# The fourth layernorm's transpose: 32x32 blocks on VectorE and SBUF-to-SBUF DMAs instead of TensorE and ScalarE

## The edit

The rows of the fourth layernorm are no longer transposed by TensorE and copied by ScalarE. VectorE transposes them in 32x32 blocks into a new tile `z3_cut`, and SyncE issues 16 SBUF-to-SBUF DMAs for each unit (4x4 blocks of 32 partitions x 256 columns, 1 KB a row), which bring the blocks to their partitions in `tn`. The tokens of a unit have another order in `tn`, so the gate product reads `tn` with strides, and the arithmetic that turns a token's number into its row changes with it. The z3 turn in TensorE's order is gone; the rk turn takes over its waits for `misc`.

```diff
+BLOCKS = P // 32
+CUT = UNIT // BLOCKS
+        z3_cut = sb("z3_blocks", [P, UNIT])
...
 SyncE, step(i), after the store of unit b = i-1 and the load of unit i+5
+                if real(b):
+                    wait(sp, z3_blocked, b)
+                    for ti in range(BLOCKS):
+                        for cj in range(BLOCKS):
+                            sp.dma_start(tn[cj * 32:(cj + 1) * 32, ti * CUT:(ti + 1) * CUT],
+                                         z3_cut[ti * 32:(ti + 1) * 32, cj * CUT:(cj + 1) * CUT]
+                                         ).then_inc(tn_loaded[b[0] % 2], 16)
...
 ScalarE, start of step(i)
-                if real(c):
-                    wait(act, z3_turned, c)
-                    wait(act, gate_done, at(c, -1))
-                    nc.scalar.activation(tn, ms[:, :], ACT.Copy).then_inc(tn_ready, 1)
...
 VectorE, step(i)
                 if real(b):
-                    wait(dve, z3_turned, at(b, -1))
                     scale_rows(3, z3, x1[:, b[0] % 2, :, :], b)
...
                 if real(d):
                     stats(0, xt[:, d[0] % 4, :, :], halves=(1,))
+                if real(b):
+                    wait(dve, z_ready[3], b)
+                    wait_dma(dve, tn_loaded[(b[0] - 1) % 2], at(b, -1), 2, BLOCKS * BLOCKS)
+                    nc.vector.transpose(z3_cut[:, :].rearrange("p (j g r) -> p g j r", j=BLOCKS, r=32),
+                                        z3.rearrange("p g (j r) -> p g j r", r=32)).then_inc(z3_blocked, 1)
                 if real(c):
                     nc.vector.max(mx[:, c[0] % 2, :], lg[:, :]).then_inc(max_ready, 1)
...
 TensorE, step(i)
-                if real(c):
-                    wait(pe, z_ready[3], c)
-                    turn_all(lambda g: z3[:, g, :], z3_turned,
-                             (t1_ready, at(f, -1)), (recep_ready, at(i, -1)), (lg_ready, at(c, -1)), halves=(1, 0))
...
-                    turn_all(lambda g: rk[:, g * P:(g + 1) * P], rk_turned, (tn_ready, c), (t1_ready, at(f, -1)))
+                    turn_all(lambda g: rk[:, g * P:(g + 1) * P], rk_turned,
+                             (t1_ready, at(f, -1)), (recep_ready, at(i, -1)), (lg_ready, at(c, -1)), halves=(1, 0))
...
                 if real(c):
-                    wait(pe, tn_ready, c)
+                    wait_dma(pe, tn_loaded[c[0] % 2], c, 2, BLOCKS * BLOCKS)
                     for h in range(2):
                         last = mm(ms[h * EXPERTS:(h + 1) * EXPERTS, 0:HALF], w_gate[:, :],
-                                  tn[:, h * HALF:(h + 1) * HALF], start=True, stop=True)
+                                  tn.rearrange("p (i h t) -> p h i t", i=BLOCKS, h=2)[:, h, :, :], start=True, stop=True)
```

More of the change, by code:

```diff
@@ L196, in metaformer_kernel @@
         rk_ready, rk_turned, x1_ready = sem("rk_ready"), sem("rk_turned"), sem("x1_ready")
-        z3_turned, tn_ready = sem("z3_turned"), sem("tn_ready")
+        z3_blocked, tn_loaded = sem("z3_blocked"), [sem("tn_loaded0"), sem("tn_loaded1")]
         gate_done, lg_ready = sem("gate_done"), sem("lg_ready")
@@ L226, in wait, with wait_dma @@
                 eng.wait_ge(s, v)
-        def wait_dma(eng, s, u, n):
-            v = 16 * (u[0] // n + 1)
+        def wait_dma(eng, s, u, n, each=1):
+            v = 16 * each * (u[0] // n + 1)
             if u[1] is not None:
-                eng.wait_ge(s, u[1] * (16 * UNROLL // n) + v)
+                eng.wait_ge(s, u[1] * (16 * each * UNROLL // n) + v)
             elif v > 0:
@@ L303, in _ @@
             load_lot(RING_OWN + 1)
-            sp.wait_ge(z3_turned, UNITS)
+            sp.wait_ge(z3_blocked, UNITS)
             load_lot(RING_OWN + 2)
@@ L735, in locate @@
                 then(nc.vector.tensor_copy(r[0], seq[:, w]))
-                ts(r[1], r[0], 9, 10, ALU.logical_shift_right, ALU.logical_shift_left)
-                ts(r[2], r[0], P - 1, 3, ALU.bitwise_and, ALU.logical_shift_left)
-                then(ts(r[3], r[0], 7, 3, ALU.logical_shift_right, ALU.bitwise_and))
+                ts(r[1], r[0], 7, 8, ALU.logical_shift_right, ALU.logical_shift_left)
+                ts(r[2], r[0], 31, 3, ALU.bitwise_and, ALU.logical_shift_left)
+                then(ts(r[3], r[0], 5, 3, ALU.logical_shift_right, ALU.bitwise_and))
                 tt(r[1], r[1], r[2], ALU.bitwise_or)
```

## The program it belongs to

```python
x = x + _L0_conv_ref(_ln_c(x), ...)          # the block
t = _to_tokens(x)                            # tokens x 128 channels
...
# in _L0_ffn_ref, x is now _ln_t(t), the fourth layernorm
logits = jnp.einsum('bsd,ed->bse', x, gate_w) + gate_b
probs = jax.nn.softmax(logits, axis=1)       # over the tokens
vals, idx = jax.lax.top_k(probs.transpose(0, 2, 1), K)
```

## The kernel as it stood

| quantity | value |
|---|---|
| profiled execution, own time / span | 1493.45 us / 1491.7 us |
| PE busy | 1394.5 us (93%) |
| DVE busy | 1200.5 us (80%) |
| ACT busy | 1195.5 us (80%) |
| POOL busy | 1131.0 us (76%) |
| granted TensorE clock, mean | 0.979 |
| period of a unit (two starts of the tanh on L502) | 699.04 to 719.41 us: 20.37 us |
| ACT's copy of the transposed rows to `tn` (L470) | 1.00 us |
| SyncE's issue of one DMA | 0.34 to 0.35 us |
| store of a unit, 512 KB, issue to landing | 2.7 us |
| load of a unit, 512 KB, issue to landing | 3.2 us |

### Profiler output for the unedited kernel

One profiled execution on the slowest core, in us unless ns is written; L12 is line 12 of the kernel. 1 busy time (PEld: TensorE's weight loads), 2 busy tenths in 40 slices (PEclk: granted clock), 3 DMA queues, 4 the chain that ended last, 5 costly groups with the idle time before them and its releaser, 6 DMA issues.

```text
span 1491.7 us, 23842 instructions
## 1 busy us (share of the span) xinstructions
PE 1394.5 (93%) x7064; PEld 940.9 (63%) x7064; DVE 1200.5 (80%) x2610; ACT 1195.5 (80%) x1715; POOL 1131.0 (76%) x1012
## 2 busy tenths in 40 slices
PE   3799999999999999999999999999999999994692
PEld 2566666666666666666667666667666667662361
DVE  4798888888888888888888888888888888776551
ACT  3689888899888899888899888899888898873220
POOL 5788888888888888888888888888888888624204
PEclk9999999999999999999999999999999999996797
DMA  2141111111111111111111111111111111005670
GB/s 84 45 196 58 57 44 56 50 49 56 56 42 56 45 53 56 56 42 56 44 57 57 54 44 56 42 56 56 51 48 56 42 56 57 26 18 213 259 318 28
DMA packets 24252, 104.36 MB, mean 70 GB/s; under 512 B 3089, under 2 KB 3089, under 8 KB 19985
## 3 DMA queue, kind: packets, MB, share of 16 engines
q1 hardware_dynamic: 23184, 101.72, 18.0%
q0 software_dynamic: 1024, 2.10, 0.5%
HBM read 69.21 MB, written 34.60 MB: 70 GB/s over the span
## 4 chain that ended last, share of the span: by engine, by line
PE 90%; DVE 3%; POOL 2%; ACT 2%; issue 1%; DMA 1%; SPq 0%; DVEq 0%; POOLq 0%; ACTq 0%
PE kv L891 29%; PE key L876 23%; PE misc L866 15%; PE misc L954 8%; PE misc L876 6%; PE misc L935 5%; PE key L1018 1%; PE misc L1018 1%; PE kv L994 1%; POOL out_dram L438 1%; DVE work L609 1%; POOL rstd L336 1%; PE key L1008 1%; DVE stats L602 1%; POOL x_tok L419 0%
## 5 line engine op out<-in xcount | busy, mean ns | idle before, releaser
L891 PE MATMUL kv<-hidden,constants 128*128 128x512 f32 x1024 | 498.2, 599 | 1.2 <-ACT hidden L455 1.2
L336 POOL TENSOR_TENSOR rstd<-var,minus_half 128x8 f32<-128x8 f32 x256 | 423.6, 1655 | 15.0
L450 ACT ACTIVATE hidden<-key,bias_key_recep 128x1024 f32<-128x1024 f32 x256 | 283.2, 1106 | 50.3 <-PE key L876 50.3
L455 ACT ACTIVATE hidden<-hidden 128x1024 f32<-128x1024 f32 x256 | 271.4, 1060 | 8.1
L891 PEld LDWEIGHTS kv<-hidden,constants 128*128 128x128 f32 x1024 | 175.8, 189 | 160.5 <-issue 113.5
L866 PEld LDWEIGHTS misc<-ident,work 128*128 128x128 f32 x1536 | 176.7, 141 | 96.6 <-issue 67.0
L357 POOL TENSOR_TENSOR work<-work,g_b_twice 128x1024 f32<-128x1024 f32 x64 | 201.7, 3152 | 32.0 <-DVE work L692 31.9
L332 POOL TENSOR_TENSOR var<-stats,eps_of_sums 128x8 f32<-128x8 f32 x256 | 79.8, 312 | 190.1 <-DVE stats L602 181.7
L876 PE MATMUL key<-y_chan_hi,w_key_recep_hi 128*128 128x512 f32 x512 | 218.0, 426 | 0.0
L459 ACT ACTIVATE z_tok<-t_tok,shift,rstd 128x128 f32<-128x128 f32 x512 | 208.9, 479 | 10.6 <-POOL shift L339 10.6
L866 PE MATMUL misc<-ident,work 128*128 128x128 f32 x1536 | 201.7, 274 | 14.0 <-DVE work L609 10.4
(11 more groups left out here) (162 smaller groups left out, 2103.3 us busy)
## 6 DMA issues: line engine op xcount, KB each, us to landing
x_tok<-x_dram SPq DMA_DIRECT2D x64, 512.0 KB, 3.2
out_dram<-x_tok SPq DMA_DIRECT2D x64, 512.0 KB, 2.7
expert_weights<-wff_dram SPq DMA_DIRECT2D x16, 1024.0 KB, 9.1
work<-wff_dram SPq DMA_DIRECT2D x8, 1024.0 KB, 12.0
hidden<-wff_dram SPq DMA_DIRECT2D x4, 1024.0 KB, 9.0
x_tok<-wff_dram SPq DMA_DIRECT2D x4, 1024.0 KB, 9.9
constants<-cst_dram SPq DMA_DIRECT2D x1, 1026.5 KB, 5.7
x_tok<-out_dram,rows POOLq DMA_INDIRECT x16, 2.5
```

What stands on the lines that cost most here:

```text
L336: tt(out=rs, in0=var, in1=g_half[:, :], op=ALU.pow).then_inc(s, 1)
L450: nc.scalar.activation(hid[:, ch, :], kps[ch % 2][:, :], ACT.Relu, bias=bias_kr[:, ch:ch + 1]).then_inc(relu_done, 1)
L455: nc.scalar.activation(hid[:, ch, :], hid[:, ch, :], ACT.Square).then_inc(sq_done, 1)
L891: last = mm(kv[:, h * HALF:(h + 1) * HALF], col("w_value")[:, ch * P:(ch + 1) * P], hid[:, ch, h * HALF:(h + 1) * HALF], start=(ch == 0), ...
```

## A guess before measuring

The prediction took TensorE (1394.5 us busy of 1491.7) and an equally tight ring through VectorE and GpSimd as the bound. It summed 1493 + 3 (loop) + 4 (drain) = 1500 us, with a range of 1478 to 1548 us.

## On the chip

Faster: a run takes 0.95% less time than it did.

The changed kernel takes 1479.78 us (median of 4 runs, 1478.1 to 1480.41) against 1492.86 us: a ratio of 0.9905, with a 95% interval of 0.989 to 0.9919. It is faster by 13 us; 1500 us had been forecast.

What follows compares the result with a forecast made beforehand.

Steps and rivals of the forecast that it cites:

- their printed length, 1.04 us: TensorE's transposes of the fourth layernorm's rows: the change was to remove 1.04 us of them per unit.
- another ring is just as tight: Steady loop: VectorE's scaling, gate product, t1 sums and z0, then GpSimd's z0 passes and root; one turn is 20.36 us.
- stays near 20.36 us: Loop's period per unit: about 0 to 0.1 us longer, 0 to 6 us over 64 units.
- 1.21 us of VectorE's idle time: VectorE's waits in the ring for TensorE and ScalarE, 0.17 + 0.59 + 0.25 + 0.20, should absorb the added transpose.
- a root ending at 738.65 us and a scaling starting at 738.75: Fourth layernorm: VectorE's scaling starts at once after GpSimd's reciprocal root, taken as a sign of the tight ring.
- The transpose's price: VectorE's added pass over 128x1024 between silu and max: taken as 1.2 us, from the scaling's 1.23 and 1.14.
- The DMAs: 16 per unit: about 16 x 0.35 = 5.6 us of SyncE plus 3 us of landing, hidden by the loop.
- about 4 us more: Drain: nothing hides the DMAs and the hidden weights' load queues behind them, about 4 us more.
- a halfway case: 1465 us, halfway to about 1430 us (period 19.3 us) if GpSimd doesn't hold the scaling; no chance of its own.
- the 3 us of loss: The loop's term in the sum: 3 us added, from 0 to 6 us over 64 units.

## Looking back

### Why the prediction was wrong

**The cause of the gain.** The kernel became 13 us faster, where 1500 us had been forecast: the loop's 56 steady units gained 27 us, the drain behind them lost 11.5 us, and the experts' part 2 us. Before, TensorE's own work set the loop's period: 20.38 us a unit, of which eight transposes took 0.87 us of its order (the prediction took their printed length, 1.04 us). With them gone and VectorE's transpose cut to 32 columns, the kernel took 1454.19 us, the period was 19.49 us, and nothing but TensorE was left in the chain of waits. The change takes the turn off TensorE, worth 0.89 us a unit or 50 us over 56 units, and gets 0.48 us of it, 27 us. The other 0.41 us are held by a ring of waits through two engines: VectorE scales z3 (the rows of the fourth layernorm), does silu, transposes, searches the maximum, does its gate product (the row with `kv`, not TensorE's product with the gate's weights), the t1 sums (the attention product added to the tokens) and z0 (the first layernorm's rows of another unit); GpSimd works on z0 and then takes z3's root, which VectorE's next scaling waits for. After the change this ring is 19.88 us long. Cutting the transpose out of it took the period to 19.49 us; taking 0.28 us of GpSimd's part out of it, by leaving out an add of epsilon, took 0.26 us off the period and the kernel to 1462.94 us.

**The step that failed: that "in the steady loop another ring is just as tight", and that the period therefore "stays near 20.36 us".** The ring was the right one, and it binds after the change as foreseen. Before the change it did not bind, and its slack was mis-sized. The prediction set 1.21 us of VectorE's idle time against a transpose of 1.2 us. The real sum starts from these rows of VectorE before (scaling, statistics behind t1, z0):

```profile
718.39 1.25 DVE L609 TENSOR_TENSOR work<-x_tok,rstd 128x1024 f32<-128x1024 f32 x1
...
726.75 1.44 DVE L602 BATCH_NORM_STATS2 stats<-t_tok 128x6 f32<-128x256 f32 x4
...
728.76 2.16 DVE L692 TENSOR_SCALAR work<-x_tok,stats,rstd 128x128 f32<-128x128 f32 x8
```

From the start of the scaling to the end of z0 it was 12.53 us before (718.39 to 730.92) and 12.13 us after (704.85 to 716.98). With 1.15 us of transpose added (start to next start), 1.55 us of waits went away. GpSimd's part, from there to the next scaling, got 0.08 us shorter, 7.83 to 7.75. Together 0.48 us, which over 56 units is the 27 us.

The missing 0.34 us lie mostly in how a wait is read. Consecutive VectorE rows overlap: the transpose is 1.23 us long, yet the next row starts 1.15 us after it. The two waits in the t1 sums, printed as 0.25 + 0.20 = 0.45 us, also cost the overlap each time: from the start of VectorE's gate product to the statistics behind t1 it was 2.97 us before (723.78 to 726.75) and 2.33 us after (710.51 to 712.84), 0.64 us. By the same measure the wait of silu, printed as 0.17, was 0.25 us; that of the gate product, printed as 0.59, was 0.54. These make 1.43 us; the last 0.12 us are spread over steps that show no wait. The Trainium skill, "Perfetto Trace Analysis", section "Optimizing Scalar/DVE Operations", says that part of a profiled VectorE instruction overlaps the next one; the trace agrees, with 0.08 us here.

**That a root ending at 738.65 us and a scaling starting at 738.75 make the ring tight** was the wrong reading. With the transpose added to the kernel before, the period stayed at 20.38 us and the time came to 1496 us, 0.15% longer. A step inside the ring can end last while other steps of it still wait for TensorE.

**The transpose's price** was right: 1.2 us foreseen, 1.23 us long and 1.15 to the next start. The Trainium skill, "Vector Engine (DVE) Microarchitecture Reference", section 3.8, says that VectorE's transpose sustains one element per cycle and lane; this trace agrees as far as a transpose of 128x1024 takes as long as a scaling of that size (1.23 us each).

**The DMAs** were rightly held hidden in the loop: with 4 instead of 16 the period was 19.91 us, against 19.90. In the drain they were under-sized: "about 4 us more" was 11.5 us. Sixteen issues in a row took 10.0 us (0.63 each) where 0.35 each was taken from the loop's single 512 KB loads and stores, and the delay came twice, as VectorE's order puts the last transpose behind the logits of the unit before, whose DMAs were late too: it waited 5.61 us for them, and with four DMAs the last transpose waited 0.23 us. With four DMAs instead of 16 the drain was 89.9 us, below the 91.2 us of before, and the kernel took 1466.84 us.

The prediction also named a halfway case, in which GpSimd no longer holds the scaling. The loop did go just over half of the way to TensorE's own period, but not for that reason: after the change the scaling still waits for GpSimd's root (0.45 us). That 1500 us came within 20 us of the measured time is in part luck, since the two errors pull apart: the loop was some 30 us better than the 3 us of loss put down for it, the drain 7.5 us worse.

### What to carry to other kernels

When work leaves the engine that sets the period, find the next-longest ring of dependences and add it up from starts to starts, over the engines it passes; the difference between the two periods caps the gain, and idle times as printed can be too small a measure of the slack, here 1.21 us against 1.55. Test it by a small cut on the less busy engine of the ring. A transfer that the loop hides is paid in full in the drain, more than once if the order of the last units chains them (here twice); fewer, larger DMAs help there though they do nothing in the loop.

### What the runs showed of the hardware

SyncE's issue of a 512 KB load or store took 0.34 to 0.36 us in the middle of the loop. The sixteen issues of 32 KB took 0.63 us each from start to start; a store that followed such a run within 0.05 us (at 1314.68 us, in the drain) took 0.58 us. The landing behind the last of the sixteen was 1.8 us. Four issues of 128 KB took 2.40 us, 0.60 each, nearly as long each as those of 32 KB.

TensorE's clock in the drain: it had no matmul from 1341 to 1349 us in the changed kernel. The view of windows (us, then busy time of PE, PEld, DVE, ACT and POOL, granted clock, DMA share, GB/s) of that stretch and of the last gate product:

```profile
1341.00:1349.00 8.00, 0.00 (x0) 0.00 (x0) 0.43 (x2) 0.00 (x0) 1.84 (x2) 0.50 0.21 53
1349.90:1352.10 2.20, 1.98 (x4) 0.30 (x4) 0.00 (x0) 0.09 (x1) 0.00 (x0) 0.50 0.91 231
```

TensorE's gate product ran at half clock, the 1.2 GHz level, in 1.98 us; in the loop it took 1.08 us. The last one of the kernel before took 1.97 us, so this is no loss of the change. The last 32 matmuls of the experts' layer took 5.46 us at a mean of 0.70, against 3.84 us at full clock before; that is 1.6 of the 2.1 us that picking, experts and scatter lost. What decides whether that stretch runs at full clock wasn't tried.
